# A state-space mixer with a following matrix layer: first scans fed directly, sums by channel tile, last batch ended tile by tile

**Profiler page.** How to read it: one execution, slowest core, us unless ns; L and a number is a source line. 1 busy time by engine, 2 the same in 40 slices (tenths; PEclk the granted TensorE clock), 3 DMA queues, 4 the chain that set the end, 5 groups by cost and what they waited for, 6 DMA issues and landing times. The chain is left out here.

```text
span 521.7 us, 7690 instructions
## 1 busy us (share of the span) xinstructions
PE 438.7 (84%) x2654; PEld 323.2 (62%) x2654; DVE 416.7 (80%) x483; ACT 414.9 (80%) x721; POOL 401.9 (77%) x316
## 2 busy tenths in 40 slices
PE   8673986896869898799978898898986996999995
PEld 3133965666756665667756666755775874777672
DVE  3467898785969999668889999647899896599964
ACT  2567879668999687697799878688989999699950
POOL 0133689987995687996898488958999499899971
PEclk9855898997999999898999999899999799899998
DMA  8685151562652000000352000000172000000002
GB/s 280 121 328 134 26 82 40 82 191 54 161 82 82 0 21 21 1 21 1 143 242 82 0 23 22 0 21 0 37 310 82 2 20 21 20 1 23 0 2 80
DMA packets 13462, 37.30 MB, mean 71 GB/s; under 512 B 1568, under 2 KB 1696, under 8 KB 11376
## 3 DMA queue, kind: packets, MB, share of 16 engines
q1 hardware_dynamic: 9168, 28.84, 14.9%
q0 software_dynamic: 3696, 7.34, 8.6%
q10 hardware_dynamic: 560, 0.64, 0.3%
HBM read 32.49 MB, written 4.33 MB: 71 GB/s over the span
## 5 line engine op out<-in xcount | busy, mean ns | idle before, releaser
L404 POOL TENSOR_TENSOR prod<-state,c_row 128x512 f32<-128x512 f32 x256 | 323.8, 1319 | 71.1 <-DVE state L587 60.3
L587 DVE TENSOR_TENSOR_SCAN state<-decay,dbu 128x512 f32<-128x512 f32 x256 | 298.9, 1207 | 62.8 <-PE dbu L705 34.6
L705 PE MATMUL dbu<-ident,bx_t 128*128 128x128 f32 x1024 | 167.7, 289 | 38.6 <-ACT bx_t L466 16.4
L477 ACT ACTIVATE decay<-delta,a_neg 128x512 f32<-128x512 f32 x256 | 170.6, 713 | 14.5 <-DVE state L587 14.0
L466 ACT ACTIVATE bx_t<-du_t,bt 128x512 f32<-128x512 f32 (+2 forms) x316 | 174.3, 624 | 2.9 <-PE dbu L705 2.6
L705 PEld LDWEIGHTS dbu<-ident,bx_t 128*128 128x128 f32 x1024 | 121.8, 147 | 88.1 <-DVE state L587 27.7
L734 PE MATMUL acc<-ident,prod 128*128 128x128 f32 x960 | 151.6, 282 | 15.2 <-POOL prod L404 14.7
L734 PEld LDWEIGHTS acc<-ident,prod 128*128 128x128 f32 x960 | 117.2, 146 | 22.3 <-POOL prod L404 19.8
L806 PE MATMUL spare<-w_ffn,h_t 128*128 128x512 f32 x96 | 44.7, 596 | 0.2 <-ACT zs L504 0.2
L411 POOL TENSOR_TENSOR work<-delta,u 128x512 f32<-128x512 f32 x16 | 20.2, 1280 | 17.4 <-DVE delta L615 17.4
L416 POOL TENSOR_SCALAR zs<-xin,zmv,zrs 128x512 f32<-128x512 f32 x16 | 33.4, 2098 | 0.1
(11 more groups left out here) (84 smaller groups left out, 339.7 us busy)
## 6 DMA issues: line engine op xcount, KB each, us to landing
c_row<-c_scratch SPq DMA_DIRECT2D x16, 1024.0 KB, 6.5
w_ffn<-factors POOLq DMA_DIRECT2D x7, 1024.0 KB, 9.1
xin<-x SPq DMA_DIRECT2D x4, 1024.0 KB, 6.6
out<-xin SPq DMA_DIRECT2D x16, 256.0 KB, 2.0
ctx_t<-ctxT SPq DMA_DIRECT2D x3, 512.0 KB, 4.3
w_ffn<-factors SPq DMA_DIRECT2D x1, 1024.0 KB, 10.0
ctx_t<-ctxT ACTq DMA_DIRECT2D x1, 512.0 KB, 5.8
w_in<-winT SPq DMA_DIRECT2D x1, 512.0 KB, 5.3
```

What stands on the lines that cost most here:

```text
L404: nc.gpsimd.tensor_tensor(prod[:, k % SPR], state[:, k % SST], c_row[:, n], ALU.mult).then_inc(multiplied, 1)
L477: nc.scalar.activation(decay[:, k % SDA], delta[:, b % 2, e], ACT.Exp, scale=a_neg[:, e, n:n + 1]).then_inc(decay_ready, 1)
L587: nc.vector.tensor_tensor_scan(state[:, k % SST], decay[:, k % SDA], dbu[k % SDBU][:], 0.0, ALU.mult, ALU.add).then_inc(scanned, 1)
L705: last = nc.tensor.transpose(dbu[k % SDBU][:, t * P:(t + 1) * P], tile, ident[:])
```

**Starting point.**

| what | value |
|---|---|
| median of 3 runs | 523.23 us (521.14 to 523.77) |
| the profiled execution | 523.52 us, span 521.7 us |
| busy: TensorE, VectorE, ScalarE, GpSimd | 438.7, 416.7, 414.9, 401.9 us |
| granted TensorE clock, mean | 0.935 of full speed |

**Reference program.**

```python
xc = conv4(in_proj_w @ ctx)              # causal convolution with 4 taps
u = silu(xc + conv_b)                    # 512 channels x 512 tokens
dt_lo, B, C = split(x_proj_w @ u)        # 16, 16 and 16 rows of 512 tokens
delta = softplus(dt_proj_w @ dt_lo + dt_proj_b)
# for every state n: a scan over the tokens
state[n] = state[n] * exp(delta * A[:, n]) + delta * u * B[n]
y = sum_n(state[n] * C[n]) + D * u
x = x + transpose(y * silu(layernorm(x)))
x = x + layernorm(x) @ sum(factors) / sqrt(8) + bias
```

**Patch.** The first row's four units are fed without transposes: TensorE spreads row B[0] over 128 partitions by a matmul with a selector, VectorE multiplies it by u, GpSimd by delta, and the scan reads the result from SBUF. The input loads and the first projection are split in two chunks, and in batch 0 one of four taps of three tiles goes to ScalarE and GpSimd. The sums are kept by channel tile instead of token tile, so that gate, residual sum and transposes are done tile by tile. The last batch runs 12 states over four tiles; the last four rows are scaled ahead and held (two in free halves of delta and du_t), and the remaining 16 units go tile by tile, four states each. All the tables are new.

```diff
 def unit_of(k):
-    b, r = k // UB, k % UB
-    if b < END:
-        return b, r // ET, r % ET
-    return (b, r // EA, r % EA) if k < UA else (b, k - UA, EA)
+    if k < UA:                       # UA = UB * END + ET * KEEP, KEEP = 12
+        return k // UB, k % UB // ET, k % ET
+    return END, KEEP + (k - UA) % HOLD, (k - UA) // HOLD
...
 # VectorE, a unit
-                if k < ET:
-                    if k == 0:
-                        dve.wait_ge(bt_ready, 1)
-                    dve.wait_ge(dut_ready, k + 1)
-                    for t in range(TT):
-                        nc.vector.tensor_scalar(bx_t[:, 0, t, e * P:(e + 1) * P], du_t[:, 0, t, e * P:(e + 1) * P],
-                                                bt[:, 0, t, DR:DR + 1], None, ALU.mult).then_inc(bx_first, 1)
+                if k < ET:
+                    dve.wait_ge(direct_ready, k + 1)
+                else:
+                    dve.wait_ge(dbu_ready, scaled(k))
...
-                nc.vector.tensor_tensor_scan(state[:, k % SST], decay[:, k % SDA], dbu[k % SDBU][:], 0.0, ALU.mult,
+                nc.vector.tensor_tensor_scan(state[:, k % SST], decay[:, k % SDA],
+                                             bu[:, k] if k < ET else dbu[k % SDBU][:], 0.0, ALU.mult,
                                              ALU.add).then_inc(scanned, 1)
...
+                elif kind == "brow":                                     # TensorE
+                    nc.tensor.matmul(bank[:], pick_b[:], xdbl[:], start=True, stop=True).then_inc(b_spread, 1)
+                elif kind == "bu":                                       # VectorE
+                    nc.vector.tensor_tensor(bu[:, j], bank_of["brow", 0, 0][:], u[:, j], ALU.mult).then_inc(bu_ready, 1)
+                elif kind == "direct":                                   # GpSimd
+                    nc.gpsimd.tensor_tensor(bu[:, j], bu[:, j], delta[:, 0, j], ALU.mult).then_inc(direct_ready, 1)
+                elif kind == "far":                                      # ScalarE, batch 0, tiles 0 to 2
+                    nc.scalar.activation(prod[:, j], bank_of["conv", b, j][:], ACT.Copy,
+                                         scale=taps[:, j, 0:1]).then_inc(tap_far, 1)
+                elif kind == "hold":                                     # ScalarE, last batch
+                    for t in range(TT):
+                        nc.scalar.activation(held_row(j)[:, t], du_t[:, b % 2, t], ACT.Copy,
+                                             scale=bt[:, b % 2, t, DR + KEEP + j:DR + KEEP + j + 1]).then_inc(bx_held, 1)
...
 # VectorE
                 elif kind == "gate":
...
+                    dve.wait_ge(zs_ready, k + 1)
+                    dve.wait_ge(summed, units_until(b, j))
+                    nc.vector.tensor_tensor(acc[j][:], acc[j][:], zs[:, j], ALU.mult).then_inc(y_gated, 1)
                 elif kind == "x1":
...
+                    tile = xin[:, b % 2, :, j * P:(j + 1) * P]
+                    nc.vector.tensor_tensor(tile, acc[j][:].rearrange("p (t c) -> p t c", c=P), tile,
+                                            ALU.add).then_inc(x1_ready, 1)
...
 # TensorE: a batch's sums start
-                    if b and e == 0:
-                        pe.wait_ge(x1_ready, TT * (b - 1) + t + 1)
+                    pe.wait_ge(x1_ready, ET * (b - 1) + e + 1)
...
 # places: before, after (batch 0 of TensorE and VectorE; last batch of TensorE)
-    x1t=(70.5, 77.5, 85.5, 94), ffn0=(71.5, 84.5, 96, 107.51), ffn=(75.5, 84.51, 96.01, 107.52)
+    x1t=(65, 79.5, 87.5, 95.51), ffn0=(99, 100, 101, 102), ffn=(99.01, 100.01, 101.01, 102.01)
-    gate=(66, 66.02, 66.04, 66.06), x1=(66.01, 66.03, 66.05, 66.07)
+    gate=(64, 65, 65.02, 68.01), x1=(64.01, 65.01, 68, 69.01)
-    ffa=(53.52, 54.5, 55.51, 55.52, 56.51, 56.52, 57.5, 58.5, 59.5, 60.5, 61.5, 62.5)
+    ffa=(57.5, 59.5, 62.5, 62.51, 62.52, 64.5, 67.5, 67.51, 67.52, 67.53, 67.54, 67.56)
```

More of the change, by code:

```diff
@@ L12 @@
 LN_EXP = "natural_log_exp_and_others"
+SILU = "silu_and_others"
 LN_EPS = 1e-5
@@ L51 @@
+    dict(conv=(-59, -49, -46, -42), usilu=(-36.98, -36.96, -36.94, -36.93), xproj=(-33,), dt=(-23, -18, -16, -4),
+         dut=(-9, -3.99, -1, -0.99), bt=(-8,), zrstd=(18,), zsilu=(25, 25.01, 25.02, 25.03), hold=(38, 40, 47, 49),
+         x1t=(62, 63, 63.01, 63.03), rstd=(63.02,)),
 ]
 DVE_AT = [
-    dict(tap=(-20, -19, -18, -17, -16, -15, -14, -13, -12, -11, -10, -9), dt=(-8, -7, -6, -4), soft=(-5, -3, -2, -1),
-         zstat=(6, 9, 11, 12), gate=(66, 66.02, 66.04, 66.06), x1=(66.01, 66.03, 66.05, 66.07),
-         wmean=(68, 68.01, 68.02, 68.03), stats=(69, 69.02, 69.04, 73), ffn=(75.01, 84.01, 96, 107)),
@@ L56 @@
[L56 to L65, removed]
+    dict(tap=(-19, -18, -17, -16, -15, -14, -13, -12, -11), dt=(-10, -9, -8, -3), soft=(-7, -4, -2, 0),
+         bu=(-6, -5, -1, 1), zstat=(2, 3, 5, 5.01), gate=(64, 65, 65.02, 68.01), x1=(64.01, 65.01, 68, 69.01),
+         stats=(70, 70.01, 70.03, 70.05), wmean=(80.01, 80.02, 80.03, 80.04), ffn=(99, 100, 101, 102.01)),
@@ new lines @@
+    dict(tap=(-62.99, -55, -53, -52.99, -52, -50, -48, -47, -45, -44.99, -44, -40), dt=(-25, -24, -20, -9),
+         soft=(-22, -18, -12, -7), zstat=(2, 5, 8, 11), gate=(64, 64.02, 65, 65.02), x1=(64.01, 64.03, 65.01, 65.03),
+         stats=(69.01, 71, 78.01, 81.01), ffn=(99, 100.01, 100.02, 106.01)),
+    dict(tap=(-57.98, -57.96, -57.94, -52.99, -52, -51, -50, -49, -48, -45, -44, -43), dt=(-30, -21, -20, -10),
+         soft=(-26, -19.99, -17, -8), zstat=(6, 6.01, 6.02, 9), gate=(64, 64.02, 66.01, 68.01),
+         x1=(64.01, 66, 68, 68.02), stats=(75, 76, 77, 85), ffn=(96, 96.01, 96.02, 103)),
@@ L66 @@
+    dict(tap=(-62.96, -62, -59, -54.99, -54, -52, -51, -50, -49.98, -47, -46.98, -46), dt=(-30, -26, -23, -13),
+         soft=(-28, -24, -22, -8), zstat=(0.03, 7, 9, 10), gate=(54, 59, 63, 63.05), x1=(54.01, 59.01, 63.01, 63.06),
+         part=(63.02, 63.03, 63.04, 63.07), stats=(63.08, 63.09, 63.1, 63.11), ffn=(63.12, 63.13, 63.14, 63.15)),
 ]
 POOL_AT = [
-    dict(factor=(None, -5, 1, 11, 21, 33, 43.01, 55.01), du=(-4, -3, -2, -1), znorm=(19, 19.01, 19.02, 22),
-         bias=(69, 75, 84, 91)),
@@ L70 @@
-    dict(du=(-27, -26.99, -21, -9), znorm=(20.01, 20.02, 20.03, 22), bias=(67, 74, 84, 90)),
-    dict(du=(-23, -22.99, -13, -12), znorm=(18, 18.01, 18.02, 18.03), bias=(72, 76, 86, 97)),
-    dict(du=(-30, -28, -27.99, -10), znorm=(19, 19.01, 19.02, 19.03), bias=(52, 53, 54, 55, 63)),
+    dict(tap=(-11, -10, -9), du=(-8, -6, -4, -3), direct=(-7, -5, -2, -1), factor=(None, 2, 14, 25, 38, 49, 60, 70),
+         znorm=(9, 9.01, 12, 17), bias=(95, 95.01, 95.02, 95.03)),
+    dict(du=(-22, -18, -14, -9), znorm=(13, 13.01, 14, 15), bias=(96, 96.01, 96.02, 97)),
@@ L129, in ssm_ffn_kernel @@
     END = NB - 1
+    UA = UB * END + ET * KEEP
+    SEL = 1
+    assert SBX == HOLD - 1 and SDBU == 2
     pe_at = schedule(UB, PE_AT, steps=2)
@@ L142, in unit_of, with scaled, units_until @@
     def unit_of(k):
-        b, r = k // UB, k % UB
-        if b < END:
-            return b, r // ET, r % ET
-        return (b, r // EA, r % EA) if k < UA else (b, k - UA, EA)
[L149 to L153, removed]
-    def row_end(r):
[L157 to L181, removed]
+        if k < UA:
+            return k // UB, k % UB // ET, k % ET
+        return END, KEEP + (k - UA) % HOLD, (k - UA) // HOLD
+    def row_end(r):
+        return ET * r
+    def scaled(k):
+        return k + 1 - ET
+    def units_until(b, e):
+        return UB * b + UB - ET + e + 1 if b < END else UA + HOLD * (e + 1)
+    early = [(0, 0), (1, 0), (0, 1), (1, 1), (2, 0), (2, 1), (0, 2), (1, 2), (2, 2), (3, 0), (3, 1), (3, 2)]
     with ExitStack() as ctx:
@@ L331, in ssm_ffn_kernel @@
                 elif kind in ("ffa", "ffn"):
-                    bank_of[s] = acc[j // EA if kind == "ffa" else j]
-                elif b == 0 and kind in ("conv", "dt", "dut"):
+                    t = early[j][0] if kind == "ffa" else j
+                    bank_of[s] = ffn_end[t]
+                    if kind == "ffa" and j == 0:
+                        bank_free[s] = held[END_BANK] and emptied(*held[END_BANK])
+                        held[END_BANK] = s
+                elif kind == "brow":
+                    bank_of[s] = dbu[SEL]
+                elif b == 0 and kind in ("conv0", "conv", "dt", "dut"):
                     bank_of[s] = acc[j]
@@ L343, in ssm_ffn_kernel, with held_row @@
                     held[i] = s
-        end_free = emptied(*held[END_BANK])
+        def held_row(j):
+            if j < 2:
+                return (delta, du_t)[j][:, NB % 2]
+            return bx_t[:, (NS * END + KEEP + j - HOLD - 1) % SBX]
         block = ctx.enter_context(nc.Block())
@@ L349, in _ @@
         def _(sp):
-            sp.dma_start(w_in[:], winT.rearrange("(k p) e -> p k e", p=P)).then_inc(in_in, 16)
+            for c in range(KT):
+                sp.dma_start(w_in[:, c], winT[c * P:(c + 1) * P, :]).then_inc(in_in[c], 16)
```

(125 more changed lines are left out.)

182 lines of the change are left out of this document (82 added, 100 removed).

**After the run.** The edit saved 3.3% of the run time.

The changed kernel takes 505.31 us (median of 4 runs, 504.62 to 508.25) against 523.5 us for the kernel before (four runs): a ratio of 0.967, 95% interval 0.962 to 0.972. The profiled execution has a span of 504.0 us at a mean granted clock of 0.97.

The account below looks back on a forecast made before the run. No engine was taken to bound the whole kernel; GpSimd's product set the best pace, 1.32 us a unit against 2.04 actual. Sum: 523 - 13 - 4 - 4 + 5 = 507 us, leaning to 505, range 491 to 518.

Parts of the forecast that it names:

- the start: First row's four scans, without transposes between: the fourth GpSimd unit product starts at 39 us instead of 53, about 13 us gained.
- the end: Last 16 units: held rows leave ScalarE only the decay, GpSimd's 1.32 us bounds; at best 9 us gained, 4 us kept.
- the batch borders: Between batches: tile by tile, sums restart after one gate instead of four; 1 to 2 us each, about 4 us gained.
- bunched products: Matrix products behind four neighbouring units, 3.44 us each, exceed two PSUM buffers' cover: 1 to 3 us a batch, about 5 lost.
- a lean of 2: Whole kernel: the terms sum to 507 us, but the prediction leans to 505 us.
- the ring: At the start VectorE scales, TensorE transposes, VectorE scans, only then scales the next tile: first scans every 4.3 us.
- the earlier projection: At the start: x-projection lands at 19 to 20 us instead of 25.9, with fewer VectorE taps and batch 1's projection moved.
- The path through GpSimd: At the start: eight products, about 10.5 us at 1.32 us; unit products from near 35 us without gap, fourth at 39.
- the strongest other side of the forecast: Four bunched products stall scans by their whole 13.8 us in three batches: 20 us more, 527 us; chance of slower 0.07.

**Why the prediction was right, and where its terms were not.**

The prediction said 505 us, as 13 us from the start, 4 from the end, 4 from the batch borders, less 5 for bunched products, and a lean of 2 for which it gave no reason. The kernel took 505.3 us. (Scan n below is the n-th of the 256 scans, 64 a batch; the lead is how much earlier it starts than in the kernel before.) By the two traces the start gave 12.7 us, the interior of batch 0 10.8 us and the end 3.8 us, and 9.4 us were lost in the middle of batch 2's units. The direction is earned, as the start alone carries most of it. That the sum came out within half a microsecond is luck: a gain of 10.8 us that the prediction didn't have cancels a loss larger, and a border gain smaller, than it said.

**The start, 13 us predicted: right, and the main cause.** The fifth scan starts 12.7 us earlier (52.9 to 40.2 us). The prediction named the ring in which VectorE scaled a tile, waited for TensorE's transposes, scanned, and only then scaled the next tile. With that ring put back in place of the direct feed the kernel took 515.3 us instead of 505.3, and the scans lay 4.3 to 6.0 us apart again. What it did not see is that the direct feed is not needed for most of this: with the first row scaled whole by ScalarE and transposed the kernel took 508.5 us. So 6.8 us come from taking the ring apart, of which at most about 2 are TensorE's clock (the transposes in the ring ran partly at half speed, 1.12 us for four against 0.60), 3.2 us from the direct feed, and what is left of the start, some 3 us, from the earlier projection. The projection itself is 5.9 us earlier; about half of that is lost with the old ring, which then runs into steps of batch 1 and of the normalisation. The path through GpSimd was drawn too smooth: its first unit product started at 36.2 us, where 35 was said, but the products took up to 2.19 us beside the scans instead of 1.32, and the fourth started at 42.7 us, not 39. The fifth scan's lead was 12.7 us all the same.

**The interior of batch 0: not in the sum.** The prediction passed over the tables of places as if they moved nothing but the matrix products and the gates. Between scans 25 and 45 the changed kernel needs 31.2 us instead of 42.0. With the old places for the steps there alone (normalisation and gate of batch 0, projections, taps and products for batch 1), the kernel took 514.2 us, 8.9 us more, and the stretch 42.3 us. This is the second cause of the outcome, nearly as large as the start. In the kernel before, the waits to see are ScalarE's, which does its list in order: it stands before a step whose input TensorE has not made (4.2 us before the gate's steps, 3.1 before the copy of the transposed B), and the next row is not scaled meanwhile. The granted clock was at half speed (1.2 GHz of 2.4) in parts of that stretch with the old places and not with the new; by TensorE's busy time there it is at most about half of the difference, 5.8 of 11.1 us (an estimate). No run changes the places and leaves the clock.

**The end, 4 us net: right in size, wrong in cause.** From scan 241 to scan 256 the time fell from 28.0 to 22.1 us, and the tail behind the last scan grew from 14.6 to 16.6 us: 3.8 us net. But the reason given, that ScalarE's four short scales and a decay at 1.90 us a unit set the pace, was wrong. With the short scales put back in the new order, the kernel took 506.2 us, which is the same within the measurement: ScalarE starts nine us ahead, and its slower pace hardly catches up in 16 units. The trace of the kernel before shows that it was not ScalarE there either. Its last decay ends at 502.6 us, 4.6 us before the last scan starts, while each of the last scans waits for TensorE's transposes, and TensorE is never idle for long (the last row is for 487 to 507 us: length, then busy us and instructions of TensorE, its weight loads, VectorE, ScalarE and GpSimd, granted clock, DMA share, GB/s):

```profile
501.85 0.72 ACT L477 ACTIVATE decay<-delta,a_neg 128x512 f32<-128x512 f32 x1
...
505.41 1.22 DVE L587 TENSOR_TENSOR_SCAN state<-decay,dbu 128x512 f32<-128x512 f32 x1 [0.51 <-PE dbu L705]
...
487.00:507.00 20.00, 19.77 (x111) 13.54 (x111) 15.65 (x17) 15.56 (x44) 17.03 (x16) 1.00 0.00 1
```

A unit there takes 1.73 us: 0.43 for the transposes of its feed, 0.43 for those of its product, and 0.86 for one early matrix product. All twelve of these products, 11.96 us of TensorE, stood between 487 us and the last scan. In the new order only five do, 4.79 us, and seven come behind the last scan, where part of the price is paid again as the longer tail. So the end is shorter by what left TensorE's list there. The rows show this; a run that moves these products alone was not made.

**The borders, 4 us: about 1.** From four units ahead of a border to eight behind it the lead changed by 0.0, -2.9 and +4.2 us. The prediction's step was that the sums restart after one gate instead of four. The tile-by-tile gates do let the sums start one by one, but all four gates, their sums, statistics and the next batch's taps still queue on VectorE; that this is what kept the gain small was not tried.

**The bunched products, 5 us lost: a loss of that kind is there, the cause given is not shown.** The prediction had four matrix products behind neighbouring units outrun the two PSUM buffers. The changed kernel loses 9.4 us of its lead between scans 161 and 173, where the products of batch 1 stand. But setting the products of batches 0 to 2 about three units apart made the kernel slower, 510.7 us, and in batches 0 and 1 moved the scans behind them by at most 0.4 us (in batch 2 it ran into GpSimd's bias additions and a fall of the clock, so nothing is told there). That also speaks against the strongest other side of the forecast, a slower kernel by bunching. What the rows show instead is a crowd: from scan 161 to 173 TensorE is busy for 29.62 of 30.00 us, while just before, from scan 153 to 161, it is busy for only 13.31 of 18.80 us. The kernel before had products in the earlier stretch:

```profile
330.00:348.50 18.50, 18.46 (x105) 12.56 (x103) 11.31 (x12) 15.08 (x24) 14.23 (x12) 0.95 0.04 14
348.50:369.10 20.60, 18.33 (x119) 13.06 (x118) 17.60 (x20) 18.55 (x33) 18.07 (x15) 1.00 0.00 1
```

The changed kernel does not:

```profile
306.80:325.60 18.80, 13.31 (x81) 9.91 (x80) 9.38 (x10) 13.05 (x21) 10.89 (x10) 0.91 0.00 1
325.60:355.60 30.00, 29.62 (x143) 17.78 (x141) 20.65 (x22) 24.95 (x41) 21.71 (x18) 1.00 0.08 29
```

(Columns: stretch and length, then as above.) The matrix products take 11.1 us of TensorE between scans 129 and 161 and 1.9 us between 161 and 173 in the kernel before, and nothing and 14.6 us after. In the changed order a token tile's product needs all four channel tiles transposed first, and those transposes are placed late. Between scans 129 and 161 the clock was also at half for 13.7 us, against 3.4 us before. Whether earlier transposes and products would give the 9 us back was not tried, so this cause stays open.

**What to carry to other kernels.**

An in-order engine that makes one piece, waits for another engine and only then makes the next piece turns latencies into a ring; look for a scan or a product whose starts lie a whole round trip apart, and make all pieces first. Where every engine is busy four fifths of the time, the places of steps in the lists can be worth as much as the steps themselves (here 8.9 us against 10.0 for the first row's ring), so a change of tables has to be costed stage by stage, and a term's size coming out right says nothing on its cause. An engine that is slower than the pace in a short stretch cost at most 1 to 2 us here, because it had a lead: ask how far ahead it starts, and which engine the late steps really wait for, not only how long one unit takes.

**What the runs showed of the hardware.**

The four scans fed from SBUF took 1.22, 2.02, 2.20 and 1.43 us, those with a PSUM input 1.19 to 1.22; GpSimd's product of 1.27 us took up to 2.20 us beside them. It went both ways. The scan at 30.66 us started while a product of GpSimd ran, which ended at 31.60 us, and took 2.02 us. The scan at 28.08 us started as GpSimd's product before it was ending (28.21 us) and took its 1.22 us, and it was the next product that was stretched:

```profile
26.94 1.27 POOL L426 TENSOR_TENSOR work<-delta,u 128x512 f32<-128x512 f32 x1
28.18 2.19 POOL L423 TENSOR_TENSOR h_t<-h_t,delta 128x512 f32<-128x512 f32 x1
```

The Trainium skill's page "SBUF — State Buffer", section "SBUF: two separate sides", says that a VectorE instruction with two SBUF inputs and a GpSimd instruction that reads SBUF take turns at one pair of ports. The trace agrees: the scans that read decay and feed from SBUF stretch up to 2.20 us, and those that read the feed from PSUM stay at 1.22 or less. A direct feed left in PSUM was not tried.
